# In a state-space scan loop, every third input term is multiplied on GpSimd, from a copy of B made by ScalarE

## The edit

A list `POOL_STEPS` has the steps 3, 6, ... 63, 21 of 64. Their input term is made by GpSimd into its own buffer PBU, from BB, an SBUF copy of B that ScalarE makes. The rows of B are spread in the order 0, 3, 1, 2, 6, 4, 5, ... instead of 0, 1, 2, 3, ...; the exps, scans and the rows of C keep their order. In the step at whose place the B of a GpSimd step is spread, ScalarE copies it between the exp and the copy of C. TensorE spreads the next B when that copy (or, as before, VectorE's input term) has read the banks. GpSimd makes the product for step it + 3 behind its product with C of step it. On VectorE the gate of y now stands ahead of the next input term instead of behind it. PBU and BB lie where the weights of the first projection were.

```diff
--- before.py
+++ after.py
@@ -106,9 +106,25 @@
 
 DT_BANKS = (4, 6, 0, 4)
 
+
+
+STEPS = NBLK * NS
+POOL_STEPS = range(3, STEPS, 3)
+B_ORDER = [0] + [it for k in range(3, STEPS, 3) for it in (k, k - 2, k - 1)]
+B_PLACE = {it: n for n, it in enumerate(B_ORDER)}
+
+
+def pool_terms(it):
+
+    return len([i for i in POOL_STEPS if i <= it])
+
+
+def dve_terms(it):
+    return it + 1 - pool_terms(it)
+
...
+    pbu_ready bb_copied hc_ready y_used hc_summed bc_ready dbu_ready b_ps c_copied c_ps y_ready out_ps p_ready sc_ps p_normed
...
@@ -207,6 +223,8 @@
         mb, mb_all = views("mamba", mb_start)
         loop = Region(c1.take(9 * T)[0])
         DBU = view(loop.take(2 * T)).rearrange("p (i t) -> p i t", i=2)
+        PBU = view((c_start, T))
+        BB = view((c_start + T, T))
         H = view(loop.take(2 * T)).rearrange("p (i t) -> p i t", i=2)
         HC = view(loop.take(3 * T)).rearrange("p (i t) -> p i t", i=3)
         CB = view(loop.take(2 * T)).rearrange("p (i t) -> p i t", i=2)
@@ -413,16 +431,24 @@
                                        start=(s == 0), stop=(s == NS - 1))
                     mm.then_inc(S["hc_summed"], 1)
 
+                def spread_b(place):
+                    s = B_ORDER[place] % NS
+                    if place > 0:
+                        before = B_ORDER[place - 1]
+                        if before in POOL_STEPS:
+                            pe.wait_ge(S["bb_copied"], pool_terms(before))
+                        else:
+                            pe.wait_ge(S["dbu_ready"], dve_terms(before))
+                    for n in range(2):
+                        mm = pe.matmul(bank(n), sel3[0:N3, s:s + 1].broadcast_to([N3, P]), bc3[0:N3, n * 512:(n + 1) * 512],
+                                       start=True, stop=True)
+                    mm.then_inc(S["b_ps"], 1)
+
                 pe.wait_ge(S["bc_ready"], 2)
                 pe.wait_ge(ld["ident"], 16)
                 for it in range(NBLK * NS):
                     s = it % NS
-                    if it > 0:
-                        pe.wait_ge(S["dbu_ready"], it)
-                    for n in range(2):
-                        mm = pe.matmul(bank(n), sel3[0:N3, s:s + 1].broadcast_to([N3, P]), bc3[0:N3, n * 512:(n + 1) * 512],
-                                       start=True, stop=True)
-                    mm.then_inc(S["b_ps"], 1)
+                    spread_b(it)
                     if it > 0:
                         pe.wait_ge(S["c_copied"], it)
                     for n in range(2):
@@ -881,6 +907,12 @@
                     if it > 0:
                         act.wait_ge(S["h_ready"], it)
                     act.activation(bank(4, 2), DT[:, m, :], ACT.Exp, scale=a_neg[:, it:it + 1]).then_inc(S["da_ready"], 1)
+                    k = B_ORDER[it]
+                    if k in POOL_STEPS:
+                        act.wait_ge(S["b_ps"], it + 1)
+                        if pool_terms(k) > 1:
+                            act.wait_ge(S["pbu_ready"], pool_terms(k) - 1)
+                        act.activation(BB, bank(0, 2), ACT.Copy).then_inc(S["bb_copied"], 1)
                     act.wait_ge(S["c_ps"], it + 1)
                     if it >= 2:
                         act.wait_ge(S["hc_ready"], it - 1)
@@ -1237,7 +1269,7 @@
 
                 def input_term(it):
                     m = it // NS
-                    dve.wait_ge(S["b_ps"], it + 1)
+                    dve.wait_ge(S["b_ps"], B_PLACE[it] + 1)
                     dve.tensor_tensor(DBU[:, it % 2, :], bank(0, 2), DTU[:, m, :], ALU.mult).then_inc(S["dbu_ready"], 1)
 
                 def gate_y(m):
@@ -1252,15 +1284,18 @@
                 input_term(0)
                 for it in range(n_it):
                     dve.wait_ge(S["da_ready"], it + 1)
-                    dve.wait_ge(S["dbu_ready"], it + 1)
+                    if it in POOL_STEPS:
+                        dve.wait_ge(S["pbu_ready"], pool_terms(it))
+                    else:
+                        dve.wait_ge(S["dbu_ready"], dve_terms(it))
                     if it >= 2:
                         dve.wait_ge(S["hc_ready"], it - 1)
-                    dve.tensor_tensor_scan(H[:, it % 2, :], bank(4, 2), DBU[:, it % 2, :], 0.0, ALU.mult, ALU.add)\
-                       .then_inc(S["h_ready"], 1)
-                    if it + 1 < n_it:
-                        input_term(it + 1)
+                    dve.tensor_tensor_scan(H[:, it % 2, :], bank(4, 2), PBU if it in POOL_STEPS else DBU[:, it % 2, :],
+                                           0.0, ALU.mult, ALU.add).then_inc(S["h_ready"], 1)
                     if it >= NS and it % NS == 1:
                         gate_y(it // NS - 1)
+                    if it + 1 < n_it and it + 1 not in POOL_STEPS:
+                        input_term(it + 1)
                     if it % NS == 4 and it // NS + 1 < NBLK:
                         softplus_out(it // NS + 1)
                 gate_y(NBLK - 1)
@@ -1607,6 +1642,14 @@
                 inverse_root(rstd[:, i:i + 1], mv[:, i, 1:2], 1.0, LN_EPS).then_inc(S["ln_rstd"], 1)
 
             def mamba():
+                def input_term(it):
+                    m = it // NS
+                    pool.wait_ge(S["bb_copied"], pool_terms(it))
+                    if it % NS <= 3:
+                        pool.wait_ge(S["dt_ready"], m + 1)
+                    pool.tensor_tensor(PBU, BB, DTU[:, m, :], ALU.mult).then_inc(S["pbu_ready"], 1)
+
+                input_term(3)
                 for it in range(NBLK * NS):
                     pool.wait_ge(S["h_ready"], it + 1)
                     pool.wait_ge(S["c_copied"], it + 1)
@@ -1614,6 +1657,8 @@
                         pool.wait_ge(S["hc_summed"], it - 2)
                     pool.tensor_tensor(HC[:, it % 3, :], H[:, it % 2, :], CB[:, it % 2, :], ALU.mult)\
                         .then_inc(S["hc_ready"], 1)
+                    if it in POOL_STEPS and it + 3 in POOL_STEPS:
+                        input_term(it + 3)
 
             def swiglu():
 
```

More of the change, by code:

```diff
@@ L107 @@
 DT_BANKS = (4, 6, 0, 4)
+STEPS = NBLK * NS
[6 more added lines that the diff above has]
+    return it + 1 - pool_terms(it)
 SEMAPHORES = """
     x_added x_ready stored xt_ready xt_ps xs_copied proj_ps u_ready z_ready dbl_ps dt_ps dtr_copied spz_ready
-    hc_ready y_used hc_summed bc_ready dbu_ready b_ps c_copied c_ps y_ready out_ps p_ready sc_ps p_normed
+    pbu_ready bb_copied hc_ready y_used hc_summed bc_ready dbu_ready b_ps c_copied c_ps y_ready out_ps p_ready sc_ps p_normed
     pt_copied pt_ps bf_ready had_ps w2h_ready hid_ready up_ps q4_copied q4_ps q4_ready qt4_copied qt4_ps gh_ready
```

## The program it belongs to

```python
proj = x @ W_in.T
xs, z = jnp.split(proj, 2, axis=-1)
...
x_dbl = u @ W_x.T
...
Bm = x_dbl[..., dt_rank:dt_rank + d_state]
Cm = x_dbl[..., dt_rank + d_state:]
dt = jax.nn.softplus(dt_r @ W_dt.T + b_dt)
A = -jnp.exp(A_log)
dA = jnp.exp(dt[..., None] * A)
dBu = dt[..., None] * Bm[:, :, None, :] * u[..., None]

def step(h, inp):
    dA_t, dBu_t, C_t = inp
    h = dA_t * h + dBu_t
    y = jnp.einsum('bds,bs->bd', h, C_t)
    return (h, y)
...
y = jnp.moveaxis(ys, 0, 1) + u * D
y = y * silu(z)
return y @ W_out.T
```

## The kernel as it stood

| what | before |
|---|---|
| median of 3 runs | 1384.05 us (1377.45 to 1384.7) |
| span of the profiled execution | 1374.4 us |
| the loop's scans | first at 64.8 us, last at 323.4 us |
| VectorE scan, of 64 | 2290 ns, 146.5 us in all |
| VectorE input term, of 64 | 1201 ns, 76.9 us in all |
| ScalarE exp, of 64 | 1118 ns, 71.6 us in all |
| ScalarE copy of C, of 64 | 1006 ns, 64.4 us in all |
| granted TensorE clock, 64 to 130 us / 260 to 326 us | 0.84 / 0.97 |

### Profiler output for the unedited kernel

The page is one execution under the profiler, slowest core; times in us unless marked ns, Lnnn a source line. Parts: engine busy times, 40 slices in busy tenths (PEclk is TensorE's granted clock), DMA queues, the critical chain, the costliest instruction groups (busy, mean ns, idle before and its releaser), DMA issues.

```text
span 1374.4 us, 13023 instructions
## 1 busy us (share of the span) xinstructions
PE 1183.5 (86%) x4056; PEld 638.1 (46%) x4056; DVE 848.6 (62%) x1830; ACT 594.5 (43%) x1377; POOL 384.1 (28%) x607
## 2 busy tenths in 40 slices
PE   8768686787787899768998998999898989999995
PEld 3222222224444348434666565656565666444442
DVE  5489999996788124785667476656566644222225
ACT  4455555552354221335663666456546642111110
POOL 0046464663034300123342424341433201000000
PEclk9879798999898999889999999999999998999997
DMA  5000000000600001300000000000000000000000
GB/s 220 0 0 0 0 1 0 1 0 0 255 1 1 0 0 53 159 0 0 1 0 1 0 1 1 1 1 1 1 1 1 1 1 0 0 0 0 0 1 31
DMA packets 3604, 25.42 MB, mean 18 GB/s; under 512 B 464, under 2 KB 1616, under 8 KB 2640
## 3 DMA queue, kind: packets, MB, share of 16 engines
q1 hardware_dynamic: 3536, 24.60, 4.4%
HBM read 23.55 MB, written 1.05 MB: 18 GB/s over the span
## 4 chain that ended last, share of the span: by engine, by line
PE 43%; DVE 21%; ACT 11%; POOL 4%; issue 4%; ACTq 0%; DVEq 0%; POOLq 0%
PE psum L764 9%; PE psum L781 4%; PE psum L518 4%; PE psum L727 4%; PE psum L628 4%; DVE arena L1258 4%; PE psum L704 3%; PE psum L662 3%; DVE arena L1458 2%; PE psum L652 2%; ACT arena L1043 2%; PE psum L526 2%; ACT psum L883 2%; ACT arena L900 2%; DVE arena L1469 2%
## 5 line engine op out<-in xcount | busy, mean ns | idle before, releaser
L1615 POOL TENSOR_TENSOR arena<-arena 128x1024 f32<-128x1024 f32 x64 | 150.8, 2356 | 176.9 <-DVE arena L1258 176.9
L1258 DVE TENSOR_TENSOR_SCAN arena<-psum,arena 128x1024 f32<-128x1024 f32 x64 | 146.5, 2290 | 12.8 <-ACT psum L883 7.9
L1458 DVE TENSOR_REDUCE arena<-psum 128x1 f32<-128x512 f32 x128 | 87.8, 686 | 96.6 <-PE psum L704 53.3
L412 PE MATMUL psum<-arena 128*128 128x512 f32 x256 | 134.3, 650 | 12.6 <-POOL arena L1615 12.6
L764 PE MATMUL psum<-arena 128*128 128x512 f32 x288 | 131.2, 599 | 0.0
L727 PE MATMUL psum<-arena 128*128 128x256 f32 x512 | 123.9, 384 | 5.6 <-ACT arena L1058 5.6
L1655 POOL TENSOR_TENSOR arena<-arena 128x512 f32<-128x512 f32 x48 | 52.7, 1097 | 261.7 <-DVE arena L1437 261.4
L704 PE MATMUL psum<-arena 128*128 128x512 f32 x256 | 123.0, 605 | 2.8 <-ACT arena L1017 2.8
L883 ACT ACTIVATE psum<-arena 128x1024 f32<-128x1024 f32 x64 | 71.6, 1118 | 111.4 <-DVE arena L1258 111.3
L727 PEld LDWEIGHTS psum<-arena 128*128 128x128 f32 x512 | 97.7, 192 | 46.1 <-issue 27.4
L1534 DVE SCALAR_TENSOR_TENSOR arena<-psum,arena 128x512 f32<-128x512 f32 x36 | 27.0, 751 | 133.8 <-PE psum L764 124.1
(11 more groups left out here) (211 smaller groups left out, 2051.6 us busy)
## 6 DMA issues: line engine op xcount, KB each, us to landing
arena<-in_moe SPq DMA_DIRECT2D x1, 7082.0 KB, 19.7
arena<-in_attn SPq DMA_DIRECT2D x1, 5408.0 KB, 23.9
arena<-in_ffn SPq DMA_DIRECT2D x1, 3136.0 KB, 10.7
arena<-in_in SPq DMA_DIRECT2D x4, 512.0 KB, 5.3
arena<-in_ctx SPq DMA_DIRECT2D x1, 2048.0 KB, 14.8
arena<-in_mamba SPq DMA_DIRECT2D x1, 1150.0 KB, 8.9
arena<-in_ttt SPq DMA_DIRECT2D x1, 1027.0 KB, 16.8
arena<-in_x SPq DMA_DIRECT2D x1, 1024.0 KB, 10.4
```

Of the source, the lines that this page charges most:

```text
L412: mm = pe.matmul(bank(6 + n), ident, HC[:, it % 3, n * 512:(n + 1) * 512], start=(s == 0), stop=(s == NS - 1))
L1258: dve.tensor_tensor_scan(H[:, it % 2, :], bank(4, 2), DBU[:, it % 2, :], 0.0, ALU.mult, ALU.add)\
L1458: step(dve.tensor_reduce(nmax[:, g % 4:g % 4 + 1], bank(2 * (h % 2) + m), AX.X, ALU.max, negate=True))
L1615: pool.tensor_tensor(HC[:, it % 3, :], H[:, it % 2, :], CB[:, it % 2, :], ALU.mult)\
```

## Timing with the edit

Change in run time: +4.4%.

The change made the kernel slower: 1443.69 us (median of 4 runs, 1439.95 to 1445.64) against 1383.76 us before (median of 4, one run more than in the table above). The ratio is 1.044, with a 95% interval of 1.042 to 1.047. The run that was profiled took 1439.95 us and has a span of 1438.1 us, 63.7 us more than the 1374.4 us of before.

What follows compares the result with a forecast made beforehand. VectorE (scan plus input term) and the scan-exp loop over ScalarE were taken to tie at 3.49 us a step. Waits of 62 us, less 2 us taken back, gave +60 us: 1444 us, range 1430 to 1456.

Steps and rivals of the forecast that it cites:

- The main cause: Mamba loop: B of steps 1, 4, ... 61 waits for exp and ScalarE's copy; 21 steps lose 62 us.
- The price of one wait: Between scan k-1 and scan k: exp, copy, spread, input term and hand-overs take 4.1 us for 1.2, +2.95 a step.
- Nothing saved on VectorE: 21 of 64 input terms leave VectorE, but each scan still waits for its exp: at most about 0.05 us saved each.
- The wait that falls on a gate and a softplus: One waiting step where ScalarE holds the next scan anyway (its 1.41 us idle): 2 us taken back.
- some tenths: Step after a waiting one: TensorE's sum may come ahead of the spread of B and cost some tenths of a us.
- holds nothing: GpSimd's added product for step k+3 ends about a scan before its use, so it delays nothing.
- The other side: Rival: ScalarE's copy really runs two steps ahead, the chain vanishes, about 1378 us; any faster result was given 2%.

## Review

### Why the prediction was right

The forecast was 1444 us in a range of 1430 to 1456; measured were 1443.7 us, 60 us above the 1383.8 us of before. The mechanism was the one forecast, but several small terms were off and cancelled. By step:

**The main cause.** It was forecast as 21 waits behind a copy. The B of steps 1, 4, ... 61 can be spread only after ScalarE has copied the B of a later step (which GpSimd is to multiply) out of the same two PSUM banks, and that copy stands in ScalarE's program behind an exp that waits for the scan before. So behind every third scan stand exp 1.12, copy 1.01, spread 0.61 and input term 1.23 us in a row, where before the exp and the input term ran side by side in 1.20 us. Plain waiting steps went from 3.49 to 6.40 us, and all 21 of them together grew by 61.1 us. The proof is in two kernels: with the added work kept on ScalarE and GpSimd but B spread in its old order, with u standing in for B in the 21 products, the kernel took 1384.7 us, beside 1382.4 for the kernel before in the same session; with the order kept and the products back on VectorE it took 1446.1 us, in one run. With only the copy moved ahead of the exp it took 1430.6 us.

**The price of one wait.** It was forecast at 2.95 us from the durations in the trace of before, and was 2.91.

**Nothing saved on VectorE.** The forecast was that a scan without an input term still waits for its exp, as both share a pair of banks, so that 0.05 us per step is all there is. Measured were 3.48 us for such a step and 3.49 us for one with its term; VectorE sat idle for 1.19 us instead.

**The wait that falls on a gate and a softplus.** 2 us were taken back there, for step 34, as ScalarE's functions for the softplus hold the next scan anyway. Steps 34 and 35 together lost 0.9 us, not 2.9, which agrees.

**What was missed, in small.** The forecast was that TensorE's sum ahead of the spread costs "some tenths" in each step behind a waiting one. Their median stayed at 3.50 us, but step 50 grew by 3.8 us. There a new block begins, and its first sum may write the banks of y only after VectorE's gate has read them (L1278); then its four matmuls took 3.75 us where such a sum takes 1.88 elsewhere, at a granted clock of 0.50 from 323 to 328 us, and the spread of B stood behind them. Before, that sum was as long (3.52 us), but the input term that the next scan needed had been made ahead of the gate:

```profile
323.35 1.26 DVE L1278 SCALAR_TENSOR_TENSOR arena<-arena,psum 128x1024 f32<-128x1024 f32 x1
...
324.75 3.75 PE L430 MATMUL psum<-arena 128*128 128x512 f32 x4 [4.05 <-DVE arena L1278]
328.30 1.06 PE L443 MATMUL psum<-arena 96*128 96x512 bf16 x2
...
329.39 1.23 DVE L1273 TENSOR_TENSOR arena<-psum,arena 128x1024 f32<-128x1024 f32 x1 [2.45 <-PE psum L443]
```

Step 51 gave 0.8 of it back. TensorE's sum also delayed some waiting steps where the granted clock fell (0.77 between 64 and 130 us, where it had been 0.84). Step 7 took 8.02 us: the copy of B ended at 109.28 us, but the spread behind it began at 110.11, since the four matmuls of the sum ahead of it took 3.62 us instead of 1.88, and the spread itself took 1.06 us instead of 0.61. From 105 to 111 us the granted clock was 0.50, the lower of TensorE's two levels (1.2 GHz); from 84 to 91 us, where a waiting step took its 6.40, it was 1.00 (2.4 GHz).

The forecast that GpSimd's added product "holds nothing" held in the plain groups: it ended at 219.39 us for a scan at 225.73. It failed at the start: GpSimd's first added product stands ahead of its first product with C, which so began only at 72.77 us, 4.5 us after its scan, and the sum that waited for it and the spread behind that sum made step 2 last 8.31 us instead of 3.50. Step 3, which ScalarE's functions had held at 7.84 us before, then took 3.48, so only 0.4 us of it remained. And the forecast had no term for the gate's new place: in three of the four blocks its second multiply ran into GpSimd's product with C and took 2.31 us instead of 1.23. Against these losses stand a few places where the loop before had lost time of its own (steps 24, 40, 43 and 51). So that the sum came out at 60 is partly luck, as the small misses cancel.

**The other side.** The rival was that a copy that truly ran ahead would let the kernel fall to 1378 us. It does not hold: with the old order of the spreads and all the added work the kernel took 1384.7 us, and with the real product, the copy ahead of the exp and the spreads ahead of TensorE's sums it took 1401.2 us, and neither is below the kernel before in its session (1382.4 and 1380.8 us). The copy can be taken off the chain in most steps, but as the exp bounds the loop as tightly as VectorE does, there was nothing to gain behind it.

### What to carry to other kernels

Before work is moved off a busy engine, find out what else ties for the length of the step: here VectorE's 3.49 us and the 3.48 us of the loop scan, exp, scan were equal, and relieving one gained nothing. A value that is "made two steps ahead" is ahead only if each instruction that makes it stands ahead in its own engine's program; follow it through every in-order engine and every single buffer, and ask what the buffer's other users now wait for. When an order is permuted, check all members of the group: putting one ahead puts the others a place behind, and each may land behind a wait that it never had.

### What the runs showed of the hardware

A VectorE multiply with both inputs in SBUF took 2.3 us instead of 1.23 when it started during a GpSimd product. Before, the gate's multiply took 1226 to 1227 ns in all four blocks; in the kernel after, where it stands 1.1 us earlier in its step, the median was 2306, and it was 1227 only in the last block, where GpSimd ran nothing beside it. The timeline of the kernel after, two products on GpSimd and the gate's multiply (L1281):

```profile
241.51 2.36 POOL L1658 TENSOR_TENSOR arena<-arena 128x1024 f32<-128x1024 f32 x1 [1.13 <-DVE arena L1293]
...
242.64 2.32 DVE L1281 TENSOR_TENSOR arena<-arena 128x1024 f32<-128x1024 f32 x1
...
243.83 3.35 POOL L1650 TENSOR_TENSOR arena<-arena 128x1024 f32<-128x1024 f32 x1
```

GpSimd's product ended at 243.87, 1.23 us after the multiply's start, and the multiply ended 1.09 us later, at 244.96. In turn the next product of GpSimd took 3.35 us instead of 2.36. The reading is that one stood still while the other ran. It works the other way round too: in the kernel where VectorE made the 21 products from the SBUF copy of B, VectorE began 0.16 us ahead of GpSimd and kept its 1.20 us, and GpSimd's product took 3.24 us instead of 2.36. The Trainium skill says the same (SBUF — State Buffer, Who interferes with whom): "A DVE instruction with two SBUF inputs contends with a GpSimd instruction that reads SBUF". The contention is over a shared pair of ports that is an exclusive lock, and "Issue order, not op shape, decides who blocks." The traces agree, with 1.1 us lost on VectorE where it came second, and 1.0 and 0.9 us on GpSimd where that did. The input terms, which read B from PSUM and only dt * u from SBUF, kept 1.20 to 1.23 us beside the same products.

TensorE's matmuls kept their program order: in the kernel with the copy of B and the spread behind it moved ahead, a spread whose banks were free at 205.97 us ran at 209.88, behind two sums. The Trainium skill (TensorE: Matmul & The Clock Gate, The mechanism) calls matmuls "strict FIFO, no reordering", which the trace bears out.
